# Ternary feed-forward weights prepared piece by piece inside the attention loops, and layer-norm moments taken chunk by chunk

**Profiler page.** The page is one execution under the profiler, slowest core; times in us unless marked ns, Lnnn a source line. Parts: engine busy times, 40 slices in busy tenths (PEclk is TensorE's granted clock), DMA queues, the critical chain, the costliest instruction groups (busy, mean ns, idle before and its releaser), DMA issues. The chain is left out here.

```text
span 1991.5 us, 31843 instructions
## 1 busy us (share of the span) xinstructions
PE 1798.0 (90%) x10689; PEld 1536.8 (77%) x10702; DVE 1174.0 (59%) x3040; ACT 976.6 (49%) x2322; POOL 511.3 (26%) x451
## 2 busy tenths in 40 slices
PE   4999999999999999699965799999999999927875
PEld 3899999988999999588854687888788878715664
DVE  7444444444444444665546577777777777655886
ACT  3454545554545544533324454545454545456764
POOL 0232323232323222000000333333333333203432
PEclk9999999999999999899987899999999999968998
DMA  4201011010101010354312101011010010020001
GB/s 161 85 23 53 27 57 53 21 53 21 53 21 53 32 64 22 102 180 154 122 51 84 26 26 40 11 40 34 16 34 21 29 40 11 12 105 1 27 21 38
DMA packets 39410, 100.62 MB, mean 51 GB/s; under 512 B 4928, under 2 KB 6592, under 8 KB 37568
## 3 DMA queue, kind: packets, MB, share of 16 engines
q1 hardware_dynamic: 39360, 99.98, 14.7%
HBM read 66.40 MB, written 25.17 MB: 46 GB/s over the span
## 5 line engine op out<-in xcount | busy, mean ns | idle before, releaser
L1277 POOL TENSOR_TENSOR head_raw<-head_raw,x_rr 128x512 f32<-128x512 f32 x128 | 133.3, 1041 | 276.0 <-DVE x_rr L1361 276.0
L535 DVE CUSTOM_DVE_ANT_0 a_prob<-a_s,a_mask 128x128 f32<-128x128 f32 x256 | 59.0, 286 | 198.6 <-PE a_s L607 196.7
L1311 ACT ACTIVATE head_raw<-head_raw,x_nb 128x256 f32<-128x256 f32 x256 | 128.5, 503 | 85.7 <-DVE x_nb L1381 78.9
L48 PE MATMUL a_bank<-a_wv_hi,xT_hi 128*128 128x256 f32 x512 | 145.8, 285 | 0.0
L50 PE MATMUL a_bank<-a_wv_hi,xT_lo 128*128 128x256 f32 x512 | 143.4, 280 | 0.0
L49 PE MATMUL a_bank<-a_wv_lo,xT_hi 128*128 128x256 f32 x512 | 142.7, 279 | 0.0
L514 DVE SCALAR_TENSOR_TENSOR a_sk<-a_e,a_sk 128x256 f32<-128x256 f32 x64 | 28.3, 442 | 178.2 <-ACT a_sk L439 178.2
L458 ACT ACTIVATE a_prob<-a_prob,a_nb 128x128 f32<-128x128 f32 x256 | 99.3, 389 | 59.0 <-DVE a_nb L540 59.0
L367 POOL TENSOR_TENSOR a_prob<-a_prob,a_rr 128x512 f32<-128x512 f32 x64 | 66.7, 1042 | 234.7 <-DVE a_rr L547 234.7
L438 ACT ACTIVATE a_e<-a_bank 128x256 f32<-128x256 f32 x128 | 49.1, 384 | 157.4 <-PE a_bank L50 157.4
L1376 DVE CUSTOM_DVE_ANT_0 head_raw<-x_s,t_mask 128x256 f32<-128x256 f32 x256 | 98.5, 422 | 38.9 <-PE x_s L50 25.6
(11 more groups left out here) (303 smaller groups left out, 5606.1 us busy)
## 6 DMA issues: line engine op xcount, KB each, us to landing
attT<-a_att SPq DMA_DIRECT2D x32, 512.0 KB, 2.6
head_raw<-attT SPq DMA_DIRECT2D x16, 1024.0 KB, 6.3
head_raw<-in_xw SPq DMA_DIRECT2D x8, 1024.0 KB, 4.9
x_qr<-x_qr_low SPq DMA_DIRECT2D x128, 64.0 KB, 2.0
X<-in_x SPq DMA_DIRECT2D x4, 1024.0 KB, 8.7
raw_q<-in_wq SPq DMA_DIRECT2D x8, 512.0 KB, 3.9
raw_k<-in_wk SPq DMA_DIRECT2D x8, 512.0 KB, 4.7
raw_v<-in_wv SPq DMA_DIRECT2D x8, 512.0 KB, 5.4
```

The costliest lines, as they stand in the source:

```text
L48: pe.matmul(out, lh, rh, start=first, stop=False)
L535: ins = dve.tensor_tensor_reduce(prob[:, h, t, :], s_ps[h][:, t * P:(t + 1) * P], mask[:, :], 1.0, -3e38, ALU.add, ALU.max, mx[:, h, t:t + 1])
L1277: pool.tensor_tensor(prob[:, t], prob[:, t], rr[:, t, :].unsqueeze(2).to_broadcast([P, 2, KEYS]), ALU.mult).then_inc(p_ready, 1)
L1311: ins = act.activation(prob[:, t, h, :], prob[:, t, h, :], ACT.Exp, bias=nb[:, t, h:h + 1], scale=X_SCALE, accum_out=rs[:, t, h:h + 1])
```

**Starting point.**

- time, median of 3 runs: 1994.74 us (1994.36 to 1996.74)
- the profiled execution's own time: 1993.27 us
- its span: 1991.5 us
- TensorE busy: 1798.0 us (90%)
- VectorE busy: 1174.0 us (59%)
- ScalarE busy: 976.6 us (49%)
- GpSimd busy: 511.3 us (26%)
- mean granted TensorE clock: 0.965

**Computes.**

```python
def weight_quant(w):
    scale = jnp.clip(jnp.mean(jnp.abs(w)), 1e-05, None)
    q = jnp.clip(jnp.round(w / scale), -1.0, 1.0) * scale
    return w + jax.lax.stop_gradient(q - w)

def hbitlinear(x, w, bits):
    xh = fwht(x)
    xq = act_quant(xh, bits)
    wq = weight_quant(w)
    return jnp.einsum('bsh,oh->bso', xq, wq)
...
    h = hbitlinear(hidden_states, w_up, ACT_BITS)     # w_up (1024, 512)
    h = jnp.square(jax.nn.relu(h))
    out = hbitlinear(h, w_down, ACT_BITS)             # w_down (512, 1024)
...
x = x + _L0_attn_ref(_layernorm(x, axis=-1), ...)
x = x + _L0_xattn_ref(_layernorm(x, axis=-1), ...)
x = x + _L0_ffn_ref(_layernorm(x, axis=-1), L0_ffn_w_up, L0_ffn_w_down)
```

**Patch.** The two weights are laid out as one array of eight pieces of 128 x 1024. In the self-attention each pair of heads loads one piece and ScalarE sums its magnitudes. The total and its inverse are formed in the latents stage, where the Hadamard matrix is also loaded and copied, and where the scratch `away` shrinks to two chunks. In the cross-attention each pair loads one piece again: ScalarE rounds it (after the step with c = 2), GpSimd subtracts the magic constant and clips above, VectorE clips below and writes it as bfloat16 (both with c = 3). In the last pair VectorE takes the moments of the chunk whose output has just been added; the roots and inverse roots follow the last step. The function `ternary_weights` is gone. `qr_low` shares its memory with `rot_swap`.

```diff
@@ segment_attention
+            load_piece(0)
             with sp.Fori(0, PAIRS - 1) as p:
...
                 for c in range(CHUNKS):
                     store(CHUNKS * p + c)
+                load_piece(p + 1)
...
                 if ahead:
                     leading_of_weight(1, pair_of[0])
+                if c == 1:
+                    act.wait_ge(piece_loaded, 16 * (pair_of[0] + 1))
+                    act.activation(piece[:, :], piece[:, :], ACT.Abs,
+                                   accum_out=sums[:, bass.ds(pair_of[0], 1)]).then_inc(piece_summed, 1)
                 if nxt:
                     project(g + 1, V)
@@ latents
+            sp.dma_start(h_raw[:, :], d["hadamard"]).then_inc(h_loaded, 16)
...
+                if c >= 2:
+                    act.wait_ge(mask_done, c - 1)
...
+            act.wait_ge(h_loaded, 16)
+            act.activation(F["h"][:, :], h_raw[:, :], ACT.Copy).then_inc(h_copied, 1)
...
+            dve.wait_ge(total_done, 1)
+            dve.tensor_reduce(total[:, :], total_ps[:, :, :], AX.X, ALU.add).then_inc(added, 1)
+            dve.wait_ge(added, 1)
+            dve.tensor_scalar(F["scale_w"][:, :], total[:, :], 1.0 / (D * FF), 1e-5, ALU.mult,
+                              ALU.max).then_inc(mean_done, 1)
+            dve.wait_ge(mean_done, 1)
+            dve.reciprocal(F["inverse"][:, :, :],
+                           F["scale_w"][:, :].unsqueeze(2).to_broadcast([P, 2, PIECES // 2])).then_inc(inverse_done, 1)
...
+            pe.wait_ge(const_ready, 2)
+            pe.matmul(total_ps[:, :, :], ones[:, :], r3(sums[:, :], PIECES // 2), start=True,
+                      stop=True).then_inc(total_done, 1)
             pe.wait_ge(w_split, 1)
@@ cross_attention
-        qr_low = sb("qr_low", [P, CHUNK], F32R)
+        qr_low = rot_swap[:, :].bitcast(F32R)
...
+                if c == 1:
+                    if not is_at(p, 0):
+                        sp.wait_ge(written, p)
+                    sp.dma_start(piece[:, :], d["ternary"][p]).then_inc(piece_loaded, 16)
...
+            def clip(p):
+                pool.wait_ge(rounded, p + 1)
+                alone(pool, lone["pool"])
+                pool.tensor_scalar(piece[:, :], piece[:, :], -MAGIC, 1.0, ALU.add, ALU.min).then_inc(clipped, 1)
...
+                if c == 3:
+                    clip(p)
...
+                if c == 2:
+                    act.wait_ge(piece_loaded, 16 * (p + 1))
+                    act.activation(piece[:, :], piece[:, :], ACT.Identity, scale=inverse[:, bass.ds(p, 1)],
+                                   bias=F["magic"][:, 0:1]).then_inc(rounded, 1)
...
             over_steps(act, step)
+            for c in range(CHUNKS):
+                root(act, S, c, CHUNKS)
...
+            def normal_terms(c):
+
+                dve.wait_ge(out_added, 4 * (STEPS - CHUNKS + c) + 4)
+                alone(dve, lone["dve"])
+                moments(dve, X, S, None, c, CHUNKS)
...
+                if c == 3:
+                    dve.wait_ge(clipped, p + 1)
+                    alone(dve, lone["dve"])
+                    dve.tensor_scalar(F["t"][:, bass.ds(p * PIECE, PIECE)], piece[:, :], -1.0, None,
+                                      ALU.max).then_inc(written, 1)
+                if is_at(p, PAIRS - 1) and not is_at(c, 0):
+                    normal_terms(before)
...
-            output(STEPS - 1, CHUNKS - 1, range(CT))
+            for c in range(CHUNKS):
+                if c == CHUNKS - 1:
+                    output(STEPS - 1, c, range(CT))
+                    normal_terms(c)
+                inverse_root(dve, S, c, CHUNKS)
+            dve.scalar_tensor_tensor(out=F["shift"][:, :], in0=F["mv"][:, :, 0], scalar=-1.0, in1=F["rstd"][:, :],
+                                     op0=ALU.mult, op1=ALU.mult).then_inc(shift_done, 1)
@@ decoder_layer
-            ternary_weights(nc, X, d, F)
-            feed_forward(nc, X, d, F, ident, out)
+        feed_forward(nc, X, d, F, ident, out)
```

More of the change, by code:

```diff
@@ L37 @@
 NEG = -1e30
+FF = 1024
+KF = FF // P
+MAGIC = 1.5 * 2.0 ** 23
+PIECES = 8
+PIECE = 2 * D * FF // P // PIECES
 ATT_SCALE = float(np.float32(128.0) ** np.float32(-0.5))
@@ L189, in heads_of, with segment_attention @@
     return attT.rearrange("(p c) d h t -> p h d c t", c=CHUNKS)
-def segment_attention(nc, X, ident, xT, w_raw, raw_loaded, d, consts_loaded, attT, head_raw, head_loaded):
+def segment_attention(nc, X, ident, xT, w_raw, raw_loaded, d, consts_loaded, attT, head_raw, head_loaded, sums):
     with ExitStack() as ctx:
@@ L239, in segment_attention @@
         linear = sb("linear", [P, 512])
+        piece = sb("piece", [P, PIECE])
         bank = [psum("bank0"), psum("bank1")]
@@ L280, in segment_attention @@
         wo_loaded = sem("wo_loaded")
+        piece_loaded, piece_summed = sem("piece_loaded"), sem("piece_summed")
         lone = {n: sem("lone_" + n) for n in ("dve", "pool")}
@@ L332, in load, with load_piece @@
                 sp.dma_start(w_raw[n][:, :], d["w" + n][p + 1]).then_inc(raw_loaded[n], 16)
+            def load_piece(p):
+                if not is_start(p):
+                    sp.wait_ge(piece_summed, p)
+                sp.dma_start(piece[:, :], d["ternary"][p]).then_inc(piece_loaded, 16)
+            load_piece(0)
             with sp.Fori(0, PAIRS - 1) as p:
@@ L967, with latents @@
 X_SCALE = float(np.float32(1.0) / np.sqrt(np.float32(192.0)))
-def latents(nc, d, T, X, x1):
+def latents(nc, d, T, X, x1, F, sums):
     with ExitStack() as ctx:
@@ L980, in sem @@
             return ctx.enter_context(nc.semaphore("k_" + name))
+        h_raw = T["h_raw"]
+        ones = sb("ones", [P, P])
+        total = sb("total_sum", [P, 2])
         w_raw = sb("w_raw", [P, KD + 1, P])
@@ L992, in latents @@
         middle = sb("middle", [P, TILES])
-        away = sb("away", [P, TILES, KEYS])
+        away = sb("away", [P, 2, CT, KEYS])
         kv_ps, tok_ps, kr_ps = ([ctx.enter_context(nc.psum_tensor(f"k_{n}{i}", [P, 512], F32)) for i in range(2)]
                                 for n in ("kv", "tok", "kr"))
+        total_ps = ctx.enter_context(nc.psum_tensor("k_total", [P, 2, PIECES // 2], F32))
+        h_loaded, h_copied, const_ready = sem("h_loaded"), sem("h_copied"), sem("const_ready")
+        total_done, added, mean_done = sem("total_done"), sem("added"), sem("mean_done")
+        inverse_done = sem("inverse_done")
         w_loaded = sem("w_loaded")
@@ L1056, in _ @@
                 act.wait_ge(ids_step, 2)
-                for t in range(c * CT, (c + 1) * CT):
-                    act.activation(away[:, t, :], kio[:, :], ACT.Square,
-                                   bias=middle[:, t:t + 1]).then_inc(away_done, 1)
+                if c >= 2:
+                    act.wait_ge(mask_done, c - 1)
+                for t in range(CT):
+                    act.activation(away[:, c % 2, t, :], kio[:, :], ACT.Square,
+                                   bias=middle[:, c * CT + t:c * CT + t + 1]).then_inc(away_done, 1)
                 act.wait_ge(tok_done, c + 1)
@@ L1064, in _ @@
                 act.activation(T["kr"][0][:, 2 * c:2 * c + 2, :], r3(kr[:, :], KEYS), ACT.Copy).then_inc(kr_hi, 1)
+            act.wait_ge(h_loaded, 16)
+            act.activation(F["h"][:, :], h_raw[:, :], ACT.Copy).then_inc(h_copied, 1)
+        @block.gpsimd
+        def _(pool):
+            pool.memset(ones[:, :], 1.0).then_inc(const_ready, 1)
+            pool.memset(F["magic"][:, :], MAGIC).then_inc(const_ready, 1)
         @block.vector
@@ L1086, in mask @@
                 dve.wait_ge(away_done, (c + 1) * CT)
-                dve.tensor_scalar(T["mask"][:, c * CT:(c + 1) * CT, :], away[:, c * CT:(c + 1) * CT, :],
+                dve.tensor_scalar(T["mask"][:, c * CT:(c + 1) * CT, :], away[:, c % 2],
                                   (LOOKBACK / 2.0) ** 2, NEG, ALU.is_gt, ALU.mult).then_inc(mask_done, 1)
@@ L1144, in rotate, with cross_attention @@
                              ALU.mult)
-def cross_attention(nc, X, d, T):
+def cross_attention(nc, X, d, T, F):
     with ExitStack() as ctx:
@@ L1179, in cross_attention @@
         qr = [sb(f"qr{h}", [P, CHUNK], F32R) for h in range(2)]
-        qr_low = sb("qr_low", [P, CHUNK], F32R)
         rot = sb("rot", [P, CHUNK])
         rot_swap = sb("rot_swap", [P, CHUNK])
+        qr_low = rot_swap[:, :].bitcast(F32R)
         prob = T["prob"]
+        piece = sb("piece", [P, PIECE])
+        S = statistics(nc, ctx, "l3_", F["mv"], F["rstd"])
         probT = parts("probT", [P, 4, 512])
@@ L1209, in cross_attention @@
         out_done, out_added = sem("out_done"), sem("out_added")
+        piece_loaded, rounded = sem("piece_loaded"), sem("rounded")
+        clipped, written = sem("clipped"), sem("written")
+        shift_done = sem("shift_done")
         lone = {n: sem("lone_" + n) for n in ("act", "dve", "pool")}
@@ L1330, in step @@
                         act.activation(wb[0][:, h], bank[h][:, :], ACT.Copy).then_inc(b_hi, 1)
```

(42 more changed lines are left out.)

**Predicted.** Predicted bounds: one stretch by a serial chain, two by TensorE. The 31.8 us gap shrinks to about 9.5 (-22); 5, 2, 0.5 and 1 are given back: -13.5, perhaps a microsecond more gain. Forecast 1980.5 us, 1973 to 1988.

**Outcome.** Faster: a run takes 0.53% less time than it did.

| | before | after |
|---|---|---|
| time, median of 5 runs | 1995.74 us (1994.36 to 1998.33) | 1984.32 us (1982.47 to 1988.24) |
| ratio to before, 95% interval | | 0.9947 (0.9931 to 0.9963) |
| span of the profiled execution | 1991.5 us | 1980.4 us |
| mean granted TensorE clock | 0.965 | 0.966 |

The kernel became 11.4 us faster. The two profiled executions differ by 11.1 us. The starts of the same instruction in both traces, stage by stage, give the ledger. Positive means that the kernel after is behind; steps are counted from 0 to 31, and steps 28 to 31 are the last pair of heads.

The account below looks back on a forecast made before the run.

Parts of the forecast that it names:

- About 5 us remain behind the last addition: Between cross-attention and feed-forward: only the last chunk's statistics, aggregation to shift and the start follow the last addition, about 5 us.
- The moments of chunks 0 and 1 cost 2.5 us each: Last cross-attention steps: 3 us of statistics per chunk before row maxima, where VectorE idled 0.34 us; 5 us together given back.
- VectorE's work ahead of the last additions costs 4.5 us: End of cross-attention: chunk 2's statistics (3 us) and three inverse roots (about 1 us each) make TensorE wait; 4.5 us.
- The writes of the pieces cost 2 us, the sums and roundings 0.5 us: VectorE's eight writes (0.7 us each) meet 0.34 us idle: 2 us; ScalarE's sums and roundings fall into its waits: 0.5 us.
- the sum: Whole kernel: -22 us gained in the gap, 5, 2, 0.5 and 1 us given back, together -13.5 us.
- The Hadamard copy costs 1 us: Latents stage: the added copy makes the stage end about 1 us later.
- A shorter pause may give a microsecond in the feed-forward: Start of the feed-forward: TensorE restarting after a shorter pause may add a microsecond of gain.

**Why the prediction was right.**

The forecast was 1980.5 us, 1973 to 1988; the time is 1984.3. The direction and the mechanism of the gain held. Of what is given back, two terms were mis-sized, both because they left out TensorE's clock.

The main cause of the 11.4 us is the ternary stage that stood alone between cross-attention and feed-forward. It was 31.75 us in which TensorE did almost nothing, and 4.87 us are left of it, a gain of 26.9. Doing the weights' part alone, with all moments still taken behind the last addition, shortened the time from step 29 of the cross-attention (it has 32, the last is step 31) to the feed-forward from 85.2 to 67.5 us. The whole kernel gained only 7.0 us (ratio 0.9961), because its feed-forward became 8.7 us longer and 5.7 us were lost ahead of step 29. Doing the moments' part alone made the kernel slower, ratio 1.0039 (1.0024 to 1.0054). The weights carry the gain, and the moments cut into it: against the weights alone, the whole change has a gap that is 8.0 us shorter and last steps that are 12.6 us longer.

Point by point:

- *About 5 us remain behind the last addition.* Measured 4.87. Four tiles' statistics took 2.48 us, and their aggregation, the inverse root and the start of the stage the rest, as reckoned.
- *The moments of chunks 0 and 1 cost 2.5 us each.* Here a size was off: they cost 4.0 and 2.9 us, 6.9 together instead of 5. The wait was sized well (2.3 us each for a score bank). What the term lacked is the granted clock, which fell to half (1.2 GHz) behind each of the two waits: 20 score matmuls behind the first took 4.00 us. With the moments moved and the weights left in their old stage, the wait before them was 2.35 us and the clock stayed at full speed; the same 20 took 2.50 us, and chunk 0 cost 2.5 us, the forecast price.
- *VectorE's work ahead of the last additions costs 4.5 us.* The largest miss: 6.8 us. Here too the clock was left out. With matmuls added in TensorE's wait of 4.05 us, and VectorE's work untouched, the last addition ended about 2.4 us earlier, and the forecast was 2.3 us short.
- *The writes of the pieces cost 2 us, the sums and roundings 0.5 us.* Measured 1.5 together: from the first query rotation to step 29 the kernel fell behind by 1.1 us, and through the self-attention by 0.4. GpSimd's clips, for which the sum has no term, took 3.63 us each and did not hold up the write: in the last pair the clip had ended 4.9 us before it. The sums did vanish into ScalarE's waits: the idle time ahead of the V copies fell by 7.4 us, against about 9.9 us of sums (8 times 1.05 and 0.19).
- *The Hadamard copy costs 1 us.* Between self-attention and cross-attention 2.1 us were lost. Of them 1.5 were lost before the Hadamard copy began, its copy added 1.1, and 0.5 came back. In the five other kernels that prepare the weights in pieces this stretch lost 1.3 to 3.4 us; its parts were not separated.
- *A shorter pause may give a microsecond in the feed-forward.* It was 1.55 us shorter in the profiled execution, but nothing shows that the pause did it: started at full clock, by added matmuls, it took 211.8 us, no less. This term is luck, and so is that the feed-forward kept its length at all: in two kernels whose feed-forward code was the same it took 221 us, a swing of 8 to 10 us for which the sum has no term.

The sum was -13.5 us up to the start of the feed-forward, and -9.55 us was measured there. Of the 4 us that are missing, 4.2 are the two terms in which the clock was left out, and the others nearly cancel.

**What to carry to other kernels.**

Work taken out of a serial stage is free only in an engine whose idle time is read at the very place where it goes: ScalarE had 2.5 us ahead of each V copy and took in 1.2 at little cost, while VectorE had 0.34 us ahead of the row maxima and 3 us of moments cost 2.9 to 4.0. Price a wait of TensorE with what follows it: two waits of 2.3 us and one of 4.05 were followed by matmuls at half pace, which cost about 1.5, 0.6 and 2.4 us more. Where two parts are changed together, time each alone; here one of the two was a loss. The same moments placed behind the last addition shortened the time from step 29 to the feed-forward by 2.5 us, from 72.0 to 69.5; the ratio was 0.9918 against 0.9947, though the medians themselves are only 1.5 us apart, as the kernel before was measured 3.2 us slower that time.

**What the runs showed of the hardware.**

TensorE's granted clock was 1.00 or 0.50 in the shortest stretches read, which are its levels of 2.4 and 1.2 GHz. It fell to 0.50 inside a wait of 4.05 us (last outputs) and inside one of 3.3 us (feed-forward with the weights' part alone), and did not fall in a wait of 1.04 us. Waits of 2.3 to 2.4 us for a score bank lie between: there were eight in four traces, and behind seven of them it fell, 0.2 to 1.3 us after the wait had ended and with TensorE busy again; behind the eighth, of 2.35 us, it stayed at 1.00. Matmuls of 128x256 came 0.12 us apart at 1.00 and 0.21 at 0.50, those of 128x512 0.23 and 0.43. The Trainium skill, "TensorE: Matmul & The Clock Gate", section "What's actually happening", says that a gate passes half or all of the clock pulses according to how busy TensorE has recently been; the traces agree, with the levels 1.00 and 0.50 and with the falls named above, each in or shortly behind a wait.

VectorE and GpSimd slowed each other where each read two float32 operands of 128x1024 to write its half of `f_v`, in the feed-forward. Whichever started first kept its pace. VectorE's half took 1.23 us when it started 0.07 us ahead of GpSimd's, and 3.18 to 3.42 us when GpSimd was first; GpSimd's took 2.4 us when first and about 3.4 when second. The Trainium skill, "GPSIMD Engine Reference", section "Specifications", says that GpSimd's interfaces to SBUF are shared with VectorE and contended for by VectorE's instructions with two inputs in SBUF; the traces agree, and their numbers fit whole instructions taking turns: together the two took 3.5 us from the first start to the last end, where 1.23 and 2.4 add up to 3.6. Mostly 0.06 or 0.07 us decided who was first. Lost three times of eight it cost some 8 us of feed-forward, and it was lost in two programs whose feed-forward code was the same as in the others. Why VectorE started late there stays open.
